# Graph attention, four layers: six whole chunks per group of the first layer instead of four

## What was changed

The list of whole chunks of the first layer grows from four of sixteen to six of sixteen in each of the four groups. Chunks 5 and 11 stay whole, 2 and 8 go back to two halves, and 1, 3, 7 and 9 become whole. The other three layers have no whole chunks before or after. ScalarE's negation of the values, which takes its stride from this list, then covers six chunks.

```diff
-WHOLE = {True: (2, 5, 8, 11), False: ()}
+WHOLE = {True: (1, 3, 5, 7, 9, 11), False: ()}
```

## What the kernel has to compute

```python
def layer(x, adj, W, a, slope):                  # W is absent in layer 2
    h = x @ W
    e = (h @ a[:64])[:, None] + (h @ a[64:])[None, :]
    e = leaky_relu(e, slope)                     # slopes 0.2, 0.01, 0.01, 0.2
    att = softmax(where(adj > 0, e, -9e15), axis=1)
    return layernorm(x + elu(att @ h))           # layer 2 has no elu
```

## The kernel as it stood

| | before |
|---|---|
| median of 3 runs | 717.0 us (714.15 to 718.77) |
| profiled execution: time / span | 715.71 us / 713.9 us |
| TensorE matmul busy | 592.5 us (83%) |
| VectorE busy | 600.6 us (84%) |
| ScalarE busy | 583.3 us (82%) |
| chain of waits, share of the span | VectorE 35%, TensorE 26%, ScalarE 16%, issue 10%, GpSimd 6%, DMA 4% |

### Profiler output for the unedited kernel

One profiled execution on the slowest core, in us unless ns is written; L12 is line 12 of the kernel. 1 busy time (PEld: TensorE's weight loads), 2 busy tenths in 40 slices (PEclk: granted clock), 3 DMA queues, 4 the chain that ended last, 5 costly groups with the idle time before them and its releaser, 6 DMA issues.

```text
span 713.9 us, 20497 instructions
## 1 busy us (share of the span) xinstructions
PE 592.5 (83%) x8864; PEld 561.8 (79%) x8864; DVE 600.6 (84%) x1193; ACT 583.3 (82%) x664; POOL 58.6 (8%) x22
## 2 busy tenths in 40 slices
PE   3477988889698798989897798979897798989990
PEld 2477878779597698989897798979797798989890
DVE  2899998999969879888869789788869789898963
ACT  1788896896598898898799898888799898979870
POOL 0000003030100100202000100202000100202010
PEclk9799999999999999999999899999999899999995
DMA  5999999998761000000001010100001010100000
GB/s 129 411 408 408 358 339 369 328 367 287 261 184 31 1 28 6 31 3 28 5 2 31 2 31 2 31 2 26 7 2 31 2 31 2 45 3 17 2 17 17
DMA packets 40973, 76.51 MB, mean 107 GB/s; under 512 B 23088, under 2 KB 23088, under 8 KB 40880
## 3 DMA queue, kind: packets, MB, share of 16 engines
q1 hardware_dynamic: 40880, 75.18, 30.3%
HBM read 74.07 MB, written 1.09 MB: 105 GB/s over the span
## 4 chain that ended last, share of the span: by engine, by line
DVE 35%; PE 26%; ACT 16%; issue 10%; POOL 6%; DMA 4%; SPq 1%; POOLq 0%; DVEq 0%; ACTq 0%
PE ps L1019 21%; ACT steps L1112 14%; DVE edges L1442 7%; DVE edges L1431 7%; POOL small L679 6%; DVE mask L1269 5%; DVE sums L619 4%; DMA stage<-in_adjT_dram 4%; PE ps L1066 1%; DVE sums L635 1%; DVE small L656 1%; PE ps L921 1%; DVE sums L629 1%; PE ps L914 1%; DVE stage L1345 1%
## 5 line engine op out<-in xcount | busy, mean ns | idle before, releaser
L1019 PE MATMUL ps<-vals,edges 128*128 128x130 f16 x8192 | 530.1, 222 | 70.5 <-DVE edges L1431 29.8
L1019 PEld LDWEIGHTS ps<-vals,edges 128*128 128x128 fp8e4 x8192 | 500.5, 97 | 93.3 <-issue 31.5
L1112 ACT ACTIVATE steps<-srow,cols 128x1024 fp8e4<-128x1024 f32 x488 | 518.1, 1137 | 5.0 <-DVE edges L1442 5.0
L1431 DVE SCALAR_TENSOR_TENSOR edges<-steps,mask 128x512 uint32<-128x512 uint32 x256 | 175.5, 686 | 39.5 <-PE ps L1019 29.4
L1442 DVE TENSOR_TENSOR edges<-steps,mask 128x512 uint32<-128x512 uint32 x240 | 164.3, 685 | 11.6 <-PE ps L1019 10.9
L679 POOL TENSOR_TENSOR small<-small,halfneg 128x8 f32<-128x8 f32 x16 | 57.9, 3618 | 645.9 <-DVE small L672 645.9
L1269 DVE TENSOR_SCALAR mask<-mask 128x1024 uint8<-128x1024 int32 x82 | 55.7, 685 | 1.5 <-DMA mask<-in_adjT_dram 1.4
L619 DVE SCALAR_TENSOR_TENSOR sums<-ps,cols,sums 128x130 f32<-128x130 f32 x128 | 36.7, 343 | 2.2 <-ACT sums L607 2.2
L645 ACT ACTIVATE sums<-sums,pcur 128x512 f32<-128x512 f32 x16 | 11.7, 731 | 29.7 <-DVE sums L638 29.5
L1269 DVE TENSOR_SCALAR mask<-stage 128x1024 uint8<-128x1024 int32 x46 | 31.5, 686 | 5.1 <-DMA stage<-in_adjT_dram 5.0
L1084 ACT COPY proj<-ps 128x264 f32<-128x264 f32 x32 | 10.9, 378 | 26.4 <-PE ps L921 25.9
(11 more groups left out here) (84 smaller groups left out, 260.4 us busy)
## 6 DMA issues: line engine op xcount, KB each, us to landing
mask<-in_adjT_dram SPq DMA_DIRECT2D x82, 512.0 KB, 6.6
stage<-in_adjT_dram SPq DMA_DIRECT2D x46, 512.0 KB, 6.3
srow<-row_scratch SPq DMA_DIRECT2D x11, 512.0 KB, 4.8
x<-in_x_dram SPq DMA_DIRECT2D x4, 256.0 KB, 4.0
out_dram<-x SPq DMA_DIRECT2D x8, 128.0 KB, 2.1
row_scratch<-proj SPq DMA_DIRECT2D x11, 4.0 KB
wall<-in_W_dram SPq DMA_DIRECT2D x6, 16.0 KB, 2.1
sums<-in_a_dram SPq DMA_DIRECT2D x4, 0.5 KB, 2.0
```

What stands on the lines that cost most here:

```text
L1019: last = nc.tensor.matmul(sums, lhs, vals[:, t, part::2, :], start=t == 0 and b % 3 == 0, stop=t == NB - 1, skip_group_check=True)
L1112: last = nc.scalar.activation(m.steps[:, c % TRING, u, :], m.srow[:, g % 2, :], ACT.Relu, scale=-K, bias=d_column(g, last_layer)[:, t:t + ...
L1431: nc.vector.scalar_tensor_tensor(edges32[:, slot(g, c, 0, first)], steps32[:, tslot], EDGE_WORD, mask, ALU.bitwise_xor, ALU.bitwise_and).t ...
```

## Forecast, written ahead of the run

The prediction took VectorE to bound the first layer, with TensorE's added 7.4 us hidden in idle time. From 717.0 us it took 5.5 us of VectorE work and added 2.0 us of waits: 713.5 us, range 709 to 719 us.

## On the chip

Change in run time: -1.1%.

| | before | after |
|---|---|---|
| median, 20 runs each | 717.41 us (713.93 to 723.51) | 709.33 us (707.49 to 714.01) |
| ratio after / before, 95% interval | | 0.9889 (0.9868 to 0.9911) |
| profiled execution: time / span | 715.71 / 713.9 us | 709.86 / 707.7 us |
| VectorE busy, instructions | 600.6 us, 1193 | 595.4 us, 1185 |
| TensorE matmul busy, instructions | 592.5 us, 8864 | 595.4 us, 8992 |

The change takes 8.1 us off (6.4 to 9.5 by the interval). The counts are those of the diff: eight VectorE instructions fewer and 128 matmuls more.

What follows compares the result with a forecast made beforehand.

Steps and rivals of the forecast that it cites:

- VectorE sets the pace of the first layer: First layer, 30 to 215 us: VectorE bounds, its waits only 13.6 us, while TensorE idles 23.6 us for its positive edges.
- TensorE's 128 added matmuls, 7.4 us, fall into its idle time: First layer, chunks 1 to 9: 128 more matmuls at 58 ns, 7.4 us, fit TensorE's 23.6 us idle behind VectorE.
- The way to 724.4 us: First layer's whole chunks: TensorE becomes the bound, its 7.4 us lands on the path; slower by over 1% had chance 0.06.
- 5.5 us of VectorE work, of which 2 us go back to waits, so 3.5 us gained: First layer: eight negative-edge instructions of 683 ns removed save 5.5 us; waits for steps and adjacency take back 2 us.
- the other layers only start earlier: Layers after the first: same work as before, only an earlier start, with no gain or loss of their own.
- give-back: First layer: a faster VectorE meets its waits for steps (3.0 us) and adjacency (3.6 us) sooner, returning 2 us.
- The term without a reason: Layers after the first: claimed to do the same work and only start earlier, with no time change added.

## Review

### Why the prediction was right in cause and short in size

The main cause of the 8.1 us is that VectorE has eight instructions fewer in the first layer. With eight instructions of the same length (677 ns) put back and no other instruction changed, the kernel took 720.8 us against 720.9 for the kernel before, a ratio of 0.9993. With VectorE's eight gone and TensorE's count of matmuls left as before, it took 0.9884 of the time before, as good as the change's own 0.9889.

*VectorE sets the pace of the first layer.* Right, by those two runs.

*TensorE's 128 added matmuls, 7.4 us, fall into its idle time.* Right, as far as the runs can tell. Leaving 128 matmuls out again gained nothing beyond the change itself (0.9884, 0.9848 to 0.9919), and 64 spare ones added to the kernel before cost nothing that can be measured (1.0013, 0.9993 to 1.0034). The way to 724.4 us, TensorE becoming the bound in whole chunks, did not come: VectorE's wait for TensorE before negative edges in the first layer was 0.3 to 2.4 us in three profiles before, and 2.0 us at most in three after.

*5.5 us of VectorE work, of which 2 us go back to waits, so 3.5 us gained; the other layers only start earlier.* This is the step that failed: the price of the eight instructions was too small. The forecast, 713.5 us, priced one at 3.5 / 8 = 0.44 us; the timed runs say 8.1 / 8 = 1.0 us (0.8 to 1.2). The measured 709.3 us is just inside the range given, 709 to 719 us, but a gain of over 1%, which came, had been given a chance of only 0.11.

As far as the traces go, the first layer is not where the sum went wrong. In the mean of three profiles of each kernel the lead is 3.9 us where VectorE makes the layer's last mask, near the 3.5 us forecast, and there was a give-back: the waits for the adjacency grew from 4.7 to 8.1 us, while those for ScalarE's steps fell from 2.9 to 2.3 us. On the way, at the third epilogue, the lead is 6.3 us. VectorE's instructions start 0.60 us apart, and seven of the eight lie ahead of that point, which makes 4.2 us; half-clock matmuls behind the waits of groups 1 and 2, three times in three profiles before and never after, make 1.5 us more at about 1.5 us each: 5.7 of the 6.3 us.

The term without a reason was the other layers, put at nothing. They do the same work, but in the traces they don't take the same time. Right behind the last mask the kernel after lost 1.7 us in the mean: TensorE idled longer for the last adjacency there (2.9 to 3.7 us against 0.2 to 2.1), and behind that its clock fell to 0.50 in two of three profiles, in none before. In the third layer it gained 1.8 us where VectorE waits 1.2 to 2.5 us before one instruction in the kernel before and at most 0.2 us in the kernel after. With some 0.8 us elsewhere the mean spans differ by 4.8 us.

That leaves 3.3 us of the 8.1 (6.4 to 9.5) that no trace holds, and the wait in the third layer without a cause. So where the part above 3.9 us arises stays open. It comes and goes with VectorE's eight instructions in the timed runs. The clock behind the waits of groups 1 and 2 is not shown to be part of it: holding it up without touching VectorE, by spare matmuls or by moving whole chunks next to the wait, moved the total by nothing that can be measured.

### What to carry to other kernels

Work taken off the engine that sets the pace can bring more than its own length: here a forecast of 3.5 us was short by more than half, and each of eight instructions of 0.68 us was worth about 1.0 us. Code that a change doesn't touch need not take the same time behind it: here 1.7 us were lost and 1.8 us gained in later layers, so a forecast that puts them at nothing needs a wider range. A stretch that visibly shortens in a trace (here 1.5 us behind a wait) is no proof that the end moves; test it by changing that alone. Where profiles of one kernel differ by 5.5 us, leave differences of 3 us to many timed runs.

### What the runs showed of the hardware

TensorE's clock fell to half (0.50, 1.2 GHz) after idle gaps of about 2 us, and not each time. In three profiles of the kernel before TensorE idled 2.29 or 2.30 us ahead of the transposes of groups 1 and 2, and the matmuls behind ran slow after three of these six gaps. In three profiles of after the gap was 1.33 or 1.34 us, and none of six was followed by slow matmuls. With the eight VectorE instructions put back the matmuls ran slow behind a gap of 1.93 us, and with 128 matmuls left out behind one of 2.01 us; at the end of the first layer gaps of 2.93 and 3.25 us were followed by full clock, gaps of 2.65 and 3.33 us by half.

VectorE's busy time overstates its pace: back-to-back instructions of 0.68 us start 0.60 us apart, so that the records overlap. Timeline of VectorE, before:

```profile
201.30 0.68 DVE L1442 TENSOR_TENSOR edges<-steps,mask 128x512 uint32<-128x512 uint32 x1
201.90 0.68 DVE L1269 TENSOR_SCALAR mask<-stage 128x1024 uint8<-128x1024 int32 x1
```

GpSimd's small instruction (128x8) took 1.6 to 6.2 us for the same work, and the two below ended only after VectorE had run out of instructions and stood idle. VectorE's instruction after it waited equally long in both kernels, first before and then after (timeline of VectorE):

```profile
112.74 0.69 DVE L685 SCALAR_TENSOR_TENSOR x<-sums,small 128x512 f32<-128x512 f32 x1 [1.54 <-POOL small L679]
```

```profile
110.17 0.69 DVE L685 SCALAR_TENSOR_TENSOR x<-sums,small 128x512 f32<-128x512 f32 x1 [1.54 <-POOL small L679]
```

With one VectorE instruction fewer in between, GpSimd's took 5.57 instead of 6.17 us: it shrank by just the 0.60 us of that instruction. The Trainium skill, page "SBUF — State Buffer", section "SBUF: two separate sides", says that a VectorE operation with two SBUF inputs and a GpSimd operation that reads SBUF take a shared pair of ports as an exclusive lock, and that the one that comes second blocks fully. The trace agrees in so far as the shortest of these GpSimd instructions took 1.64 us and these two ended 1.5 us after VectorE's last; which instructions held the ports, no run here shows.
